# Scores from two 12-bit fp32r parts in 50 rows a head, two heads side by side in the array, in place of three bf16 parts in 99 rows

### What does this kernel compute?

```python
def _L0_xattn_ref(x, y, Wq, bq, Wk, bk, Wv, bv, W1, b1, W2, b2):
    q = (x @ Wq + bq).reshape(B, N, NUM_HEADS, HEAD_DIM)
    k = (y @ Wk + bk).reshape(B, M, NUM_HEADS, HEAD_DIM)
    v = (y @ Wv + bv).reshape(B, M, NUM_HEADS, HEAD_DIM)
    scores = jnp.einsum('bnhd,bmhd->bhnm', q, k) * scale
    attn = jax.nn.softmax(scores, axis=-1)
    out = jnp.einsum('bhnm,bmhd->bnhd', attn, v).reshape(B, N, IMAGE_DIM)
    h = jax.nn.relu(out @ W1 + b1)
    return h @ W2 + b2
...
x = x + jnp.tanh(g_xattn[0]) * _L0_xattn_ref(_layernorm(x), ctx_768, ...)
x = x + jnp.tanh(g_ffn[0]) * _L0_ffn_ref(_layernorm(x), ...)
```

### What was edited?

Each value is split into two parts that fp32r holds instead of three bf16 parts. A head then needs 48 rows (high-high, high-low, low-high) and two more for the negated maximum, 50 in all, and stays four bytes a value. Two heads lie at partitions 0 and 64 (`rows_of`), and the products are issued in pairs, one head from each half: score, score, then row-max, row-max. Key chunks become 402, 400, 400 and 400 columns, with one key repeated at the end. The split takes one subtraction instead of two subtractions and a cast; the parts are stored separately, and k and q are laid out by four DMAs each instead of three. The rows of ones in k are filled by GpSimd and no longer loaded.

```diff
...
+SP = S + 1
+CHUNKS = [(0, 402), (402, 400), (802, 400), (1202, 400)]
 QCHUNKS = HG * 4
 ACH = QT * QCHUNKS
 LEAD = 1
-PARTS = 3 * DH * 2
+PARTS = 3 * DH
...
-K_WORDS, Q_WORDS, V_WORDS = HG * S // 2, HG * QB // 2, KT * HG * (DH + 1)
+K_WORDS, Q_WORDS, V_WORDS = PG * SP, PG * QB, KT * HG * (DH + 1)
...
+HEAD_CHUNKS = [(2 * p + side, c) for p in range(PG) for c in range(4) for side in range(2)]
+LAST_CHUNK = HEAD_CHUNKS[-1]
+
+
+def nth_chunk(t, h, c):
+    return t * QCHUNKS + HEAD_CHUNKS.index((h, c))
+
+
+def rows_of(h, count):
+    return slice(h % 2 * HALF, h % 2 * HALF + count)
...
+            rows = nc.alloc_sbuf_tensor_at(f"rows{g}", [128, K_WORDS + Q_WORDS], F32, offset=region_at + 4 * at)
+            k_rows.append(rows[:, 0:K_WORDS].rearrange("p (a s) -> p a s", a=PG))
+            q_rows.append(rows[:, K_WORDS:K_WORDS + Q_WORDS].rearrange("p (a n) -> p a n", a=PG))
...
+        q_scr = [dram(f"q_scr{m}", [HM, 2, DH, T], F32) for m in range(2)]
+        k_scr = [dram(f"k_scr{m}", [HM, 2, DH, SP], F32) for m in range(2)]
...
+        def scores_of(x):
+
+            return x.bitcast(F32R)
...
+                scr = (k_scr if kind == "k" else q_scr)[m]
+                sp.wait_ge(part1_ready, c + 1)
+                for j in range(2):
+                    if j and c in ON_VECTOR:
+                        sp.wait_ge(split_v, ON_VECTOR.index(c) + 1)
+                    elif j:
+                        sp.wait_ge(split_g, ON_GPSIMD.index(c) + 1)
+                    sp.dma_start(scr[:, j, :, c0:c0 + n], part(c, j, n)).then_inc(stored[c], 16)
...
-                m, h0 = g * HG // HM, g * HG % HM
+                m, p0 = g // 2, g % 2 * PG
                 for c in range(NPROJ):
                     if PROJ[c][:2] == ("k", m):
-                        sp.wait_ge(stored[c], 16)
-                for row, parts in ((0, 3), (3, 2), (5, 1)):
-                    src = k_scr[m][3 - parts:3, :, :].rearrange("j (d h) n -> (j d) h n", h=HM)
-                    sp.dma_start(k_rows[g][row * DH:(row + parts) * DH, :, :],
-                                 src[:, h0:h0 + HG, :]).then_inc(k_relaid[g], 16)
+                        sp.wait_ge(stored[c], 32)
+                sp.wait_ge(k_ones, 2 * (g + 1))
+                for side in range(2):
+                    src = k_scr[m][side * PM + p0:side * PM + p0 + PG, :, :, :]
+                    row = side * HALF
+                    sp.dma_start(k_rows[g][row:row + DH, :, :],
+                                 src[:, 0, :, :].rearrange("a d n -> d a n")).then_inc(k_relaid[g], 16)
+                    sp.dma_start(k_rows[g][row + DH:row + 3 * DH, :, :],
+                                 src.rearrange("a j d n -> (j d) a n")).then_inc(k_relaid[g], 16)
...
-                for j in range(3):
-                    sp.wait_ge(neg_split, s.count(3, j + 1))
-                    sp.dma_start(q_rows[s.g][PARTS + j:PARTS + j + 1, :, :].rearrange("p h n -> p (h n)"),
-                                 neg_parts[:, j, :]).then_inc(neg_rows, 16)
+                for j in range(2):
+                    if j == 0:
+                        wait(sp, neg_high, s.count(1, 1))
+                    else:
+                        wait(sp, spare_free, s.use("neg") + 1)
+                    for side in range(2):
+                        row = side * HALF + PARTS + j
+                        sp.dma_start(q_rows[s.g][row:row + 1, :, :].rearrange("p a n -> p (a n)"),
+                                     neg_parts[side * PG * QT:(side + 1) * PG * QT, j, :]).then_inc(neg_rows, 16)
...
+            for g in range(NG):
+                for side in range(2):
+                    pool.memset(k_rows[g][side * HALF + 32:(side + 1) * HALF, :, :], 1.0).then_inc(k_ones, 1)
+            pool.wait_ge(k_ones, 2 * NG)
+            for c in ON_GPSIMD:
...
-                act.activation(part(c, 0, n), full[:, 0:n], ACT.Copy).then_inc(part1_ready, 1)
-
-            def second_part(c):
-
-                n = PROJ[c][3]
-                act.wait_ge(split_g, 2 * ON_GPSIMD.index(c) + 1)
-                act.activation(part(c, 1, n), SPLIT[c % SPLIT_BUFS][1][:, 0:n], ACT.Copy).then_inc(part2_ready, 1)
...
-                n, i = PROJ[c][3], ON_VECTOR.index(c)
-                full, rest, _ = SPLIT[c % SPLIT_BUFS]
+                n = PROJ[c][3]
                 dve.wait_ge(part1_ready, c + 1)
-                dve.tensor_tensor(out=rest[:, 0:n], in0=full[:, 0:n], in1=part(c, 0, n),
-                                  op=ALU.subtract).then_inc(split_v, 1)
-                dve.wait_ge(split_v, 3 * i + 1)
-                dve.tensor_copy(part(c, 1, n), rest[:, 0:n]).then_inc(split_v, 1)
-                dve.wait_ge(split_v, 3 * i + 2)
-                dve.tensor_tensor(out=part(c, 2, n), in0=rest[:, 0:n], in1=part(c, 1, n),
+                dve.tensor_tensor(out=part(c, 1, n), in0=SPLIT[c % SPLIT_BUFS][0][:, 0:n], in1=part(c, 0, n),
                                   op=ALU.subtract).then_inc(split_v, 1)
...
-                    dve.tensor_copy(neg_parts[:, 0, :], ps_m[0:HG * QT, 0:128]).then_inc(neg_split, 1)
+                    dve.tensor_copy(scores_of(neg_parts[:, 0, :]), ps_m[0:HG * QT, 0:128]).then_inc(neg_high, 1)
                 if j == 1:
-                    wait(dve, neg_split, s.count(3, 1))
-                    dve.tensor_tensor(out=neg_rest[:, :], in0=ps_m[0:HG * QT, 0:128], in1=neg_parts[:, 0, :],
+                    wait(dve, neg_high, s.count(1, 1))
+                    dve.tensor_tensor(out=neg_parts[:, 1, :], in0=ps_m[0:HG * QT, 0:128], in1=neg_parts[:, 0, :],
                                       op=ALU.subtract).then_inc(spare_free, 1)
-                if j == 2:
-                    wait(dve, spare_free, s.use("neg") + 1)
-                    dve.tensor_copy(neg_parts[:, 1, :], neg_rest[:, :]).then_inc(neg_split, 1)
-                if j == 3:
-                    wait(dve, neg_split, s.count(3, 2))
-                    dve.tensor_tensor(out=neg_parts[:, 2, :], in0=neg_rest[:, :], in1=neg_parts[:, 1, :],
-                                      op=ALU.subtract).then_inc(neg_split, 1)
...
-                pe.matmul(ps_a[:, ring_bank(g_local, ACH), 0:n], q_rows[s.g][0:PARTS, h, t * 128:(t + 1) * 128],
-                          k_rows[s.g][0:PARTS, h, c0:c0 + n], start=True, stop=True).then_inc(a_filled, 1)
+                rows = rows_of(h, PARTS)
+                pe.matmul(ps_a[:, ring_bank(g_local, ACH), 0:n],
+                          scores_of(q_rows[s.g][rows, h // 2, t * 128:(t + 1) * 128]),
+                          scores_of(k_rows[s.g][rows, h // 2, c0:c0 + n]),
+                          start=True, stop=True).then_inc(a_filled, 1)
...
-                        pe.matmul(score_bank(s, j)[0:keys, :], k_rows[s.g][0:PARTS + 3, h, kt * 128:kt * 128 + keys],
-                                  q_rows[s.g][0:PARTS + 3, h, :], start=True, stop=True).then_inc(scores_ready, 1)
-                        next_chunks(1)
+                        rows = rows_of(h, PARTS + 2)
+                        pe.matmul(score_bank(s, j)[0:keys, :],
+                                  scores_of(k_rows[s.g][rows, h // 2, kt * 128:kt * 128 + keys]),
+                                  scores_of(q_rows[s.g][rows, h // 2, :]), start=True, stop=True).then_inc(scores_ready, 1)
+                        if h % 2:
+                            next_chunks(2)
...
-    def d_major(a):
+    def side_major(a):
 
         a = np.asarray(a)
-        return a.reshape(-1, 2, HM, DH).transpose(0, 1, 3, 2).reshape(-1, D)
+        return a.reshape(-1, 2, PM, 2, DH).transpose(0, 1, 3, 2, 4).reshape(-1, D)
...
```

More of the change, by code:

```diff
@@ L24 @@
 from contextlib import ExitStack
-F32, BF16, U32, I32 = mybir.dt.float32, mybir.dt.bfloat16, mybir.dt.uint32, mybir.dt.int32
+F32, F32R, U32 = mybir.dt.float32, mybir.dt.float32r, mybir.dt.uint32
 ALU, ACT, AX = mybir.AluOpType, mybir.ActivationFunctionType, mybir.AxisListType
@@ L45 @@
 RING = 3
-KC = -(-S // 4)
-CHUNKS = [(c * KC, min(KC, S - c * KC)) for c in range(4)]
+SP = S + 1
+CHUNKS = [(0, 402), (402, 400), (802, 400), (1202, 400)]
 QCHUNKS = HG * 4
@@ L50 @@
 LEAD = 1
-PARTS = 3 * DH * 2
+PARTS = 3 * DH
 LATE_LOADS = 10
 HM = 8
+PM = HM // 2
+PG = HG // 2
+HALF = 64
 CH = C // 2
-K_WORDS, Q_WORDS, V_WORDS = HG * S // 2, HG * QB // 2, KT * HG * (DH + 1)
+K_WORDS, Q_WORDS, V_WORDS = PG * SP, PG * QB, KT * HG * (DH + 1)
 GROUP_WORDS = K_WORDS + Q_WORDS + V_WORDS
@@ L196, in row_max_chunks @@
         if n0 + ahead < STEPS:
-            out += [(ahead, t, h, c) for h in range(HG) for c in range(4)]
+            out += [(ahead, t, h, c) for h, c in HEAD_CHUNKS]
     return out
@@ L214, in dram @@
             return nc.dram_tensor(name, shape, dt, kind="Internal").ap()
+        region_at = -(-nc.sbuf_base // 32) * 32
         region = sb("region", [128, 3 * EX * 2 * D], F32)
@@ L220, in flamingo @@
             at = g * GROUP_WORDS
[L221 to L224, removed]
```

(110 more changed lines are left out.)

### What did one profiled run look like?

The page is one execution under the profiler, slowest core; times in us unless marked ns, Lnnn a source line. Parts: engine busy times, 40 slices in busy tenths (PEclk is TensorE's granted clock), DMA queues, the critical chain, the costliest instruction groups (busy, mean ns, idle before and its releaser), DMA issues.

```text
span 912.4 us, 15045 instructions
## 1 busy us (share of the span) xinstructions
PE 808.5 (89%) x4286; PEld 306.4 (34%) x4286; DVE 641.1 (70%) x1425; ACT 518.9 (57%) x1019; POOL 91.2 (10%) x91
## 2 busy tenths in 40 slices
PE   7688899999999998999999989999999999837670
PEld 4433233333333432333333323333433322524330
DVE  4388888888885686888757768887577877165230
ACT  3444577777765565776656657776466789120110
POOL 0034600000000000000000000000000000703561
PEclk8889799999999997999999979999999999978795
DMA  7896301001010201010101010101010520860135
GB/s 205 174 265 121 87 1 25 5 22 25 2 26 2 47 26 25 4 25 3 26 2 47 26 28 1 25 3 26 2 47 26 162 73 8 271 209 27 27 33 100
DMA packets 46436, 51.47 MB, mean 56 GB/s; under 512 B 8094, under 2 KB 43535, under 8 KB 45568
## 3 DMA queue, kind: packets, MB, share of 16 engines
q1 hardware_dynamic: 43516, 45.14, 18.7%
q0 software_dynamic: 2832, 5.25, 3.1%
HBM read 33.67 MB, written 16.24 MB: 55 GB/s over the span
## 4 chain that ended last, share of the span: by engine, by line
PE 74%; DVE 8%; issue 5%; ACT 4%; DMA 4%; another core or an unknown queue 2%; SPq 1%; POOL 0%; DVEq 0%; ACTq 0%; POOLq 0%
PE ps_v L1200 22%; PE ps_a L1149 20%; PE ps_s L1223 18%; DVE cmax L881 4%; PE ps_m L1174 3%; PE ps_s L1319 2%; PE ps_s L1114 2%; PE ps_m L1180 2%; ACT region L779 2%; DMA q_scr<-cand_space 1%; DVE xn L836 1%; PE ps_m L1190 1%; PE ps_m L1170 1%; DMA bqk<-in_bqk 1%
## 5 line engine op out<-in xcount | busy, mean ns | idle before, releaser
L881 DVE TENSOR_REDUCE cmax<-ps_a 128x1 f32<-128x401 f32 (+1 forms) x1024 | 519.0, 565 | 122.4 <-PE ps_a L1149 121.8
L779 ACT ACTIVATE region<-ps_s 128x512 f32<-128x512 f32 (+1 forms) x807 | 421.8, 608 | 167.4 <-PE ps_s L1223 166.9
L1149 PE MATMUL ps_a<-region 96*128 96x401 bf16 (+1 forms) x1024 | 348.7, 345 | 23.3 <-DVE cmax L881 13.1
L1223 PE MATMUL ps_s<-region 99*128 99x512 bf16 (+1 forms) x807 | 310.2, 388 | 14.3 <-ACT region L779 8.7
L1200 PE MATMUL ps_v<-region 128*17 128x512 f32 (+1 forms) x1664 | 221.5, 604 | 0.7 <-ACT region L779 0.6
L1149 PEld LDWEIGHTS ps_a<-region 96*128 96x128 bf16 x1024 | 101.2, 99 | 253.9 <-DVE cmax L881 176.5
L1223 PEld LDWEIGHTS ps_s<-region 99*128 99x128 bf16 (+1 forms) x807 | 80.4, 100 | 126.9 <-ACT region L779 53.0
L617 POOL DMA_INDIRECT token_slot<-cand_id_scr,place_slot x8 | 8.4, 1048 | 668.3 <-DVE place_slot L1030 666.1
L1200 PEld LDWEIGHTS ps_v<-region 128*17 128x17 f32 (+1 forms) x1664 | 27.7, 95 | 59.5 <-ACT region L779 51.8
L1102 PE MATMUL ps_s<-zeros 128*128 128x256 f32 x88 | 26.2, 462 | 14.5 <-DVE finalists L1019 13.3
L808 ACT ACTIVATE xn_t<-ps_s,eb_sb 128x256 f32<-128x256 f32 x16 | 7.5, 474 | 43.7 <-PE ps_s L1319 36.0
(11 more groups left out here) (155 smaller groups left out, 433.4 us busy)
## 6 DMA issues: line engine op xcount, KB each, us to landing
region<-in_ew SPq DMA_DIRECT2D x10, 1024.0 KB, 9.6
region<-q_scr SPq DMA_DIRECT2D x16, 192.0 KB, 3.4
region<-k_scr SPq DMA_DIRECT2D x4, 600.4 KB, 7.3
x_in<-in_x SPq DMA_DIRECT2D x4, 512.0 KB, 8.5
region<-q_scr SPq DMA_DIRECT2D x16, 128.0 KB, 3.0
odd_sum<-zeros SPq DMA_DIRECT2D x1, 2048.0 KB, 10.4
att_raw<-pv_raw SPq DMA_DIRECT2D x64, 32.0 KB, 1.9
out<-x SPq DMA_DIRECT2D x4, 512.0 KB, 3.5
```

Source lines behind the costliest of these rows:

```text
L779: act.activation(probs[0:keys, (s.g * KT + kt) % 2, h, :], score_bank(s, j)[0:keys, :], ACT.Exp, scale=SCALE).then_inc(exp_done, 1)
L881: dve.reduce_max(cmax[:, s.g % 2, col:col + 1], ps_a[:, ring_bank(g_local, ACH), 0:CHUNKS[c][1]], AX.X).then_inc(a_free, 1)
L1149: pe.matmul(ps_a[:, ring_bank(g_local, ACH), 0:n], q_rows[s.g][0:PARTS, h, t * 128:(t + 1) * 128], k_rows[s.g][0:PARTS, h, c0:c0 + n], sta ...
L1223: pe.matmul(score_bank(s, j)[0:keys, :], k_rows[s.g][0:PARTS + 3, h, kt * 128:kt * 128 + keys], q_rows[s.g][0:PARTS + 3, h, :], start=True ...
```

### What were the times without the change?

| | before |
|---|---|
| time, median of 3 runs | 903.45 us (902.56 to 903.48) |
| profiled execution, span | 912.4 us |
| TensorE matmul busy (PE) | 808.5 us, 89% |
| VectorE busy (DVE) | 641.1 us, 70% |
| ScalarE busy (ACT) | 518.9 us, 57% |
| GpSimd busy (POOL) | 91.2 us, 10% |
| row-max products, L1149, 1024 | 348.7 us busy |
| score products, L1223, 807 recorded | 310.2 us busy |

### Did it help?

Slower: a run takes 10.2% more time than it did.

The change makes the kernel slower: 998.3 us (992.0 to 1009.0, 4 runs) against 903.5 us, ratio 1.102 with a 95% interval of 1.099 to 1.106. The profiled execution was the slowest of the four, 1009.0 us at a mean granted clock of 0.844; the other three took 992.0 to 998.7 us at 0.856 to 0.866, so the profile shows the loss some 10 us too large. The profile of before has a stretch after the last step some 11 us longer than in any other run of this study, so the stages are compared here and not the spans.

A forecast was written before the change was run, and what follows sets the result against it. TensorE was taken to set the pace (483 of 500 us busy); 40 us off plain tiles, 28 us off MLP or router tiles, 5 us off the prologue, less 10 us: 903 - 63 = 840 us, range 812 to 898 us.

The forecast's parts named there:

- the saving on which the forecast rests: Plain tile in the steps: score and row-max products of two heads overlap, taking 0.9 us less a tile, to 1.9 us of TensorE.
- The two halves overlap, so some 1.8 us of products in a tile becomes 0.9 us: Score and row-max products of a tile: 4.5 times 0.39 us halves if the two heads' products overlap, 0.9 us less.
- these loads: Weight loads of four bytes in the products: with pairs waiting for one of three banks, 10 us taken back from the gain.
- A column of fp32r costs what a bf16 column cost: Score and row-max products: fp32r columns assumed as cheap as bf16, a condition for 0.9 us less a tile.
- The rival of the forecast: Score and row-max products: halves take turns, fp32r streams at f32 pace, about 1300 us; slower had 0.16.
- VectorE's 2.50 us then sets the plain tile, at about 2.57 us: Plain tiles in the steps: VectorE's maxima become the limit, some 160 tiles times 0.25 us give 40 us.
- About 0.85 us off each tile with MLP work: The 33 tiles that also carry MLP or router work: TensorE stays the limit, about 0.85 us less each, 28 us.
- 5 us off the prologue: Prologue: two split operations fewer a projection, but fills of ones on GpSimd added, counted as 5 us gained.

### Why was the prediction wrong?

The forecast was 840 us (812 to 898), faster; measured were 998 us, 10% slower. The main cause, which the forecast left out altogether, is TensorE's granted clock. With 48 or 50 rows at work in a product where 96 or 99 were, the mean clock fell from 0.94 to 0.86 (0.844 in the profiled execution). It is shown from both sides: cutting the bf16 products of the old kernel to 48 and 50 rows took the kernel from 904 to 1250 us with a clock of 0.646; running the new kernel's products over 128 rows brought the clock to 0.952 and the time from 998 to 968 us although the products then could not overlap. The first leaves out half of the products of parts and the second sums two heads; both also have a smaller scale of the exponential, and the second fills unused rows with zeros, while the other work stays. The second cause is that the saving on which the forecast rests did not come: a plain tile (one of the 13 key tiles of a step, without MLP or router work) grew at full clock from 2.82 to 2.96 us.

- **What the clock cost.** In the 16 steps after, the lower clock held for about 181 us. A plain tile takes 4.71 us in the median there and 2.96 us at full clock, so these are some 38 tiles at 1.75 us more, about 67 us; before, by the same sum (27 us in tiles of 5.33 against 2.82 us), about 13 us. The prologue, from the first row-max product to the first score product, took 75 us at the lower clock throughout, 20 us more than before; with 128 rows it took 55 us, as before. That is an estimate of some 74 of the 106 us by which the stages up to the last step grew in the profiled execution; at the old clock the kernel would still have been some 30 us slower than before. The run over 128 rows agrees: it took 30 us less although each of some 160 plain tiles took 0.26 us more, about 42 us, so that the clock gave back about 72 us.
- **How it falls.** Before, both falls in the middle of the steps come after a pause of TensorE of 2.6 and 2.8 us, and full clock is back 10 us later. After, some falls, at 453 and 498 us, have no pause of even 0.9 us in the 40 us ahead, and from 622 to 660 us TensorE worked without one and kept the lower clock. The Trainium skill, page "TensorE: Matmul & The Clock Gate", section "What's actually happening", says that the gate follows how busy the engine has been; here 37.97 of 38 us were busy at 0.50, so what the profile counts as busy did not by itself bring the full clock back.
- **The two halves overlap, so some 1.8 us of products in a tile becomes 0.9 us.** Half right. The halves do overlap: a row-max product and a score in different halves begin 10 ns and end 0.06 us apart. But a product waits for its own weights, and a load of 128 four-byte columns takes 0.186 us in the median where bf16 took 0.098 us. Six products took 0.71 us from the first start to the last; read as bf16 in the same layout they took 0.42 us, and the kernel 925 us. The forecast named these loads and gave them, together with the waits of the pairs for a bank, 10 us. Over all 128 rows and in the old order, where the clock is back and no pairs wait, the kernel took 943.5 us, 39 us more than before, with a weight load in the gap between products. On the load, the section "Weight-path perf modes" of the same page of the Trainium skill agrees: fast weight loading is on for 128 weights of a type other than FP32, and the profile lists these operands as f32.
- **A column of fp32r costs what a bf16 column cost.** Right: over all 128 rows, where no two products overlap, a score of 512 fp32r columns takes 0.39 to 0.40 us and comes every 0.42 us with a row-max product between, against 0.38 and 0.39 us in bf16 before. The rival of the forecast, 1300 us with the halves taking turns and fp32r at the pace of f32, did not happen.
- **VectorE's 2.50 us then sets the plain tile, at about 2.57 us.** Wrong: the tile takes 2.96 us at full clock, and VectorE waits. Two scores issued together reach the fourth score before the first exponential has freed its bank in the ring of three, and TensorE, working in order, stands 0.65 us. In the old kernel the pair order alone made a tile 2.98 us and the kernel 922 us. In the new one the alternating order gave back only 9 us, since the tile stayed at 2.96 us.
- **About 0.85 us off each tile with MLP work.** Wrong: such a tile went from 4.73 to 4.87 us.
- **5 us off the prologue.** Wrong: the first row-max product came 5 us later, at 48.7 us, and the first score 25 us later.

These costs overlap and are not a sum that gives the 95 us exactly. Not tried were halves with more rows at work in each, and a deeper ring of score banks.

### What carries over to other kernels?

Before cutting the rows of a product, or packing small products into a part of the array, look at the granted clock after the change and not only at columns and busy time: columns cost nearly twice as much at the lower clock (a tile's products with v took 1.84 us instead of 0.98 us), and a stretch of products with few rows can stay there. Two products overlap only as far as their weights come in time, so count the loads of a wider type. Pairs ask for a ring with room for both beyond what the reader holds, though a deeper ring was not tried here; read from the timeline which earlier reader frees the bank of the last product before changing the order.

### What was not expected of the hardware?

The granted clock answered to the rows of a product although columns and order were the same and TensorE was no less busy: bf16 products of 48 and 50 rows, one after the other, had a mean clock of 0.646, and from 300 to 400 us 0.50 with TensorE busy all the time; fp32r products of 48 and 50 rows in two halves 0.844 to 0.866; the same in bf16, which overlap more, 0.907; bf16 products of 96 and 99 rows 0.938 to 0.947; fp32r products of 128 rows 0.952 to 0.954. And bf16 operands read from every second position of a four-byte layout cost nothing visible: their loads took 94 ns in the median.
